# A graph layer on one Trainium2 core: four tiles of gathered rows fetched row by row on SyncE's queue

## The chip, the cores and the metric

One NeuronCore of a Trainium2 chip runs the whole program. The time is that of the device in microseconds, the median of several executions; the profile is one execution taken by the hardware profiler.

## What is computed

The reference is one residual layer of a graph network over 50000 nodes and 50000 edges, the edges sorted by destination:

```python
h = silu(edge_scalars @ fc_w1 / sqrt(8));  weight = h @ fc_w2 / sqrt(64)
f_s, f_v = lin1(xs, xv);  sc_s, sc_v = sc(xs, xv)          # on the nodes
gs, gv = f_s[edge_src], f_v[edge_src]                      # gather by source
edge_feat = concat(gs*ys*w1, sum(gv*yv)*w4, gs*yv*w2, gv*ys*w3)
mid = segment_sum(edge_feat, edge_dst) / sqrt(16)          # scatter by destination
angle = 0.1 * (mid_s @ lin3_w) / sqrt(96)
y = cos(angle) * (sc_s, sc_v) + sin(angle) * lin2(mid)
out = layernorm(x + y)
```

All values are float32. A node's row is 160 numbers, in the kernel 161 with the node's attribute in front (`ROWA` = 161, 644 bytes).

## The kernel before, in words

Edges are taken in 391 tiles of 128, two tiles (`j` = 0 and 1) to a pair, 196 pairs. There are three stages.

*Zeroing.* SyncE writes zeros over the accumulator `acc` in HBM with 50 DMAs of 644 KB (line 235), while GpSimd already gathers rows for the first 120 tiles (`2 * AHEAD`).

*Edges.* `gather(n)` (lines 315 to 330) is one indirect DMA on GpSimd: 128 rows of `xa`, or of `x_odd` for an odd tile, whose numbers stand in column `n` of `src_sb`, land in a ring `x_sb` of 48 pairs (`X_RING`). For the first tile of a pair it waits until the pair that had the slot has been transposed (`xt_ready`) and its attributes used (`q_done`), and until the previous pair on the same one of 16 semaphores has landed. TensorE transposes the rows of a pair (line 493, three transposes for a pair), multiplies, transposes the products and combines the edges of a tile that share a destination; ScalarE and VectorE copy and multiply between these steps. A combined tile goes into a ring of 48 pairs (`RING`), and `scatter(t)` (lines 332 to 343) adds its 128 rows to `acc` by one accumulating indirect DMA on GpSimd. It waits for the tile to be combined (`comb_copied`) and for the scatter two tiles before to have landed (`scattered[j]`), because rows of one destination may stand in tiles that follow each other.

The order on GpSimd is written out by hand (lines 345 to 357): 120 gathers, the wait for the zeroed accumulator, then steps of two tiles, in each of the first 186 steps one or two of the 271 gathers that are left, spread evenly, and then two scatters. The last 20 tiles (`TAIL` = 10) have scatters alone:

```python
left, over = edge_tiles - 2 * AHEAD, NT - 2 * TAIL
for t in range(0, NT, 2):
    if t < over:
        for n in range(t * left // over, (t + 2) * left // over):
            gather(2 * AHEAD + n)
    for u in range(t, min(t + 2, edge_tiles)):
        scatter(u)
```

SyncE has nothing to do in this stage until slots of the ring `x_sb` come free for good, since the node stage's first input lies in the same memory: `load_x_last` (line 252) first waits for pair 151, `load_x` (line 260) then loads groups as later pairs are done.

*Nodes.* When all scatters have landed, SyncE loads `acc` in batches (line 274), and 98 groups of four tiles go through self connection, rotation by the angle, and layer norm; SyncE stores each group (line 282).

Every engine that reads gathered rows calls `wait_gathered(eng, pair)` (line 99): TensorE before the transposes of line 493, VectorE before the multiplication of line 713.

Of the kernel before, what the change touches and what calls it, by code (L numbers as in the profile page):

```python
# [6 lines left out]
P = 128  # L7
NS, NV, MU = 64, 96, 32
ROW = NS + NV
ROWA = ROW + 1  # L10
# [6 lines left out]
X_RING = 48  # L17
GATHER_SEMS = 16
AHEAD = 60
TAIL = 10  # L20
# [6 lines left out]
LOADED = 3  # L27
STAGED = 4
Y_RING = 18
EPS = 1e-5  # L30
NEIGHBORS = 16.0

# [17 lines left out]
        eng.wait_ge(sem, count)  # L50


def gnn_program(nc, edge_tiles, xa, x_odd, x_last, src, dst, dst_rows, ea4, ea8t, constants, acc, out):
    fp32, i32, u16 = mybir.dt.float32, mybir.dt.int32, mybir.dt.uint16
    ALU, ACT = mybir.AluOpType, mybir.ActivationFunctionType
    NT = dst.shape[1]
    NPAIR = NT // 2
    NG = NT // G
    NODES = NT * P
# [22 lines left out]
    def group_rows(t, s):  # L82

        b, i = LOAD_OF[s]
        return batch_rows(t, b)[:, i * G:(i + 1) * G, :]

    def wait_gathered(eng, pair):

        tiles = len(range(2 * pair, min(2 * pair + 2, edge_tiles)))
        eng.wait_ge(gathered[pair % GATHER_SEMS], pair // GATHER_SEMS * 32 + tiles * 16)  # L90

    def wait_x(eng, b):

# [5 lines left out]
    with ExitStack() as ctx:  # L99
        def sb(name, shape, dt=fp32):  # L100
            return ctx.enter_context(nc.sbuf_tensor(name, shape, dt))
# [4 lines left out]
        def sem(name):  # L106
            return ctx.enter_context(nc.semaphore(name))
# [22 lines left out]
        CS_COLUMNS = LOADED * BATCH * G * ROWA  # L130
        shared = sb("shared", [P, CS_COLUMNS + Y_RING * G * ROW])
        cs_sb = shared[:, 0:CS_COLUMNS].rearrange("p (b j c) -> p b j c", b=LOADED, c=ROWA)
        y_sb = shared[:, CS_COLUMNS:CS_COLUMNS + Y_RING * G * ROW].rearrange("p (s j c) -> p s j c", s=Y_RING, c=ROW)
        at = 0
# [27 lines left out]
        x_sb = x_shared[:, 0:X_RING * 2 * ROWA].rearrange("p (s c) -> p s c", s=X_RING)  # L162
# [34 lines left out]
        prep = sem("prep")  # L197
        weights_scaled = sem("weights_scaled")
        gathered = [sem(f"gathered{s}") for s in range(GATHER_SEMS)]
        src_in = sem("src_in")  # L200
        e8_in = [sem(f"e8_in{s}") for s in range(ROUNDS)]
        dstrow_in = [sem(f"dstrow_in{s}") for s in range(ROUNDS)]
        scattered = [sem(f"scattered{j}") for j in range(2)]
        xt_ready, z_ready, f_ready, w_ready = sem("xt_ready"), sem("z_ready"), sem("f_ready"), sem("w_ready")
# [3 lines left out]
        q_done, prod_done, feat_done = sem("q_done"), sem("prod_done"), sem("feat_done")  # L208
# [18 lines left out]
        @block.sync  # L227
        def _(sp):

            sp.dma_start(src_sb[:, :], src).then_inc(src_in, 16)  # L230
            sp.dma_start(constants_sb[:, :], constants).then_inc(consts, 16)
            sp.wait_ge(zeroed_tile, 1)
            for c in range(ZEROS):
                wait(sp, acc_zeroed[c % ZEROING], c // ZEROING * 16)
                sp.dma_start(acc_z[c, :, :], zeros[:, :]).then_inc(acc_zeroed[c % ZEROING], 16)
            for z in range(ZEROING):
                sp.wait_ge(acc_zeroed[z], 16 * len(range(z, ZEROS, ZEROING)))

            def ring_free(columns):

                pairs = min(NPAIR, NPAIR - X_RING + -(-columns // (2 * ROWA)))
                sp.wait_ge(xt_ready, pairs)
                sp.wait_ge(q_done, pairs)

            def load_x_last(b):
                g, count = BATCHES[b]
                if b < LOADED:
                    ring_free((b + 1) * BATCH * G * (ROW - P))
                else:
                    over, groups = BATCHES[b - LOADED]  # L250
                    sp.wait_ge(xnt_ready, over + groups)
                sp.dma_start(xl_sb[:, b % LOADED, 0:count * P], batch_rows(x_last, b).rearrange("p j c -> p (j c)")
                             ).then_inc(xl_in[b % LOADED], 16)

            def load_x(b):
                g, count = BATCHES[b]
                if b < LOADED:
                    for i in range(count):
                        ring_free(XL_COLUMNS + (b * BATCH + i + 1) * G * ROWA)
                        sp.dma_start(xn_sb[:, b, i * G:(i + 1) * G, :], batch_rows(xa, b)[:, i * G:(i + 1) * G, :]  # L260
                                     ).then_inc(xn_in[b], 16)
                else:
                    over, groups = BATCHES[b - LOADED]
                    sp.wait_ge(x_added, over + groups)
                    sp.wait_ge(xnt_ready, over + groups)
                    sp.wait_ge(triga_done, b - LOADED + 1)
                    sp.dma_start(xn_sb[:, b % LOADED, 0:count * G, :], batch_rows(xa, b)).then_inc(xn_in[b % LOADED], 16)

            def load_acc(b):
                g, count = BATCHES[b]  # L270
                if b >= LOADED:
                    over, groups = BATCHES[b - LOADED]
                    sp.wait_ge(y_done, over + groups)
                sp.dma_start(cs_sb[:, b % LOADED, 0:count * G, :], batch_rows(acc, b)).then_inc(acc_in[b % LOADED], 16)

            def store(s):
                sp.wait_ge(norm_done, s + 1)
                if s >= TAIL_FIRST:
                    sp.wait_ge(norm_pool, s + 1 - TAIL_FIRST)
                if s >= TAIL_MIDDLE:  # L280
                    sp.wait_ge(norm_dve, s + 1 - TAIL_MIDDLE)
                sp.dma_start(group_rows(out, s), y_sb[:, s % Y_RING, :, :]).then_inc(stored[s % Y_RING], 16)

            for b in range(LOADED):
                load_x_last(b)
            for b in range(LOADED):
                load_x(b)
            for j in range(2):
                sp.wait_ge(scattered[j], 16 * len(range(j, edge_tiles, 2)))
            sp.wait_ge(comb_copied, NT)  # L290
            for b in range(LOADED):
                load_acc(b)
            stores = 0
            for b in range(LOADED, NB):
                load_x(b)
                load_x_last(b)
                load_acc(b)
                g, count = BATCHES[b - 1]
                while stores < g - BATCH - 5:
                    store(stores)  # L300
                    stores += 1
            for s in range(stores, NG):
                if s != NG - 2:
                    store(s)
            for s in range(Y_RING):
                sp.wait_ge(stored[s], 16 * len(range(s, NG, Y_RING)))

        @block.gpsimd
        def _(pool):
# [7 lines left out]
            def gather(n):  # L317

                g, j = n // 2, n % 2
                sem_at, slot = g % GATHER_SEMS, x_slot(g)  # L320
                if j == 0:
                    if g >= X_RING:
                        pool.wait_ge(xt_ready, g - X_RING + 1)
                        pool.wait_ge(q_done, g - X_RING + 1)
                    if g >= GATHER_SEMS:
                        pool.wait_ge(gathered[sem_at], g // GATHER_SEMS * 32)
                pool.indirect_dma_start(  # L327
                    out=x_sb[:, slot, j * ROWA:(j + 1) * ROWA], out_offset=None, in_=(xa, x_odd)[j],
                    in_offset=bass.IndirectOffsetOnAxis(ap=src_sb[:, n:n + 1], axis=0),
                ).then_inc(gathered[sem_at], 16)  # L330
# [12 lines left out]
                ).then_inc(scattered[j], 16)  # L343

            pool.wait_ge(src_in, 16)
            for n in range(2 * AHEAD):
                gather(n)
            for z in range(ZEROING):
                pool.wait_ge(acc_zeroed[z], 16 * len(range(z, ZEROS, ZEROING)))

            left, over = edge_tiles - 2 * AHEAD, NT - 2 * TAIL
            for t in range(0, NT, 2):
                if t < over:
                    for n in range(t * left // over, (t + 2) * left // over):
                        gather(2 * AHEAD + n)
                for u in range(t, min(t + 2, edge_tiles)):
                    scatter(u)

# [51 lines left out]
            for g in range(NG):  # L410
                b, i = LOAD_OF[g]
# [536 lines left out]
def layouts(x, src, dst, edge_attr_4, edge_attr_8, node_vec1, sc_w0, sc_w1, lin1_w0, lin1_w1, fc_w1,  # L948
            fc_w2, lin2_w0, lin2_w1, lin3_w, tiles, edge_tiles):

    n, e = x.shape[0], src.shape[0]
    rows = tiles * P
    f32 = np.float32
    xa = np.zeros((rows, ROWA), f32)
# [9 lines left out]
    src_p, dst_p = by_tile(src.astype(np.int32), 0), by_tile(dst.astype(np.int32), n)  # L964
    ea4, ea8 = by_tile(edge_attr_4, 0), by_tile(edge_attr_8, 0)
# [30 lines left out]
    def two_tiles(w):  # L996
# [18 lines left out]
    constants = np.concatenate([np.pad(values[name], ((0, P - shape[0]), (0, 0)))  # L1015
                                for name, shape in CONSTANTS.items()], axis=1)
# [4 lines left out]

        "x_last": np.ascontiguousarray(xa[:, 1 + P:]),
        "src": src_p,
        "dst": dst_p,
        "dst_rows": np.ascontiguousarray(np.ascontiguousarray(np.concatenate([dst_p.T, np.full((1, P), -1, np.int32)])).view(np.uint16)[:, ::2]),
        "ea4": ea4,
# [26 lines left out]
```

## Time and profile before

| | us |
|---|---|
| median of 3 executions | 1568.81 |
| lowest, highest | 1567.88, 1571.60 |
| span of the profiled execution | 1569.3 |
| GpSimd busy | 1288.7 (82%) |
| TensorE busy | 1271.9 (81%) |
| VectorE busy | 932.0 (59%) |
| ScalarE busy | 816.3 (52%) |

The profiled execution has no time of its own beside its span; the span is 0.5 us above the median of the three. Busy time leaves out register, semaphore and DMA-issuing instructions; GpSimd's indirect DMAs are counted, since there the engine itself makes the descriptors. A gap is the time in which an engine was idle before an instruction, and the name behind it is what ended last before the instruction began; "issue" means that nothing which the profile shows was waited for. The queue of an engine is written with a q (SPq is SyncE's).

### The profile page before, as it was taken

How to read it: one execution, taken by the hardware profiler on the slowest of the kernel's cores; microseconds unless marked ns; L12 is line 12 of the kernel's file. 1: busy time of each engine (PE TensorE's matmuls, PEld its weight loads, DVE VectorE, ACT ScalarE, POOL GpSimd, SP SyncE). 2: the span in 40 equal slices, each digit the busy share in tenths (PEclk: the TensorE clock that was granted, in tenths of full speed). 3: DMA queues.
4: the chain of work that ended last, by engine and by line, in shares of the span. 5: the costliest groups of instructions: out<-in, count | busy, mean ns of one | idle time of the engine just before them, and what ended most of it. 6: DMA issues, size and time to landing. Idle time of an engine off the chain costs nothing. (4 is left out here: it accounts for less than half of the span.)

```text
span 1569.3 us, 28908 instructions
## 1 busy us (share of the span) xinstructions
PE 1271.9 (81%) x8524; PEld 1122.5 (72%) x8524; DVE 932.0 (59%) x4681; ACT 816.3 (52%) x1877; POOL 1288.7 (82%) x1052
## 2 busy tenths in 40 slices
PE   6999999999999677667777676777866829888884
PEld 5888888888888666666666666666765717777774
DVE  4777777777777444344444444444444508999998
ACT  3666666666666334333343333333333404888896
POOL 7777888888887788788887888888887769999997
PEclk9999999999999888888898888888787959999997
DMA  9993444444444444444444444445444557999984
GB/s 370 382 376 85 68 66 68 67 68 67 68 67 66 66 58 60 55 61 65 60 58 63 65 78 75 59 67 83 76 68 73 84 121 309 388 400 395 402 332 181
DMA packets 116153, 220.57 MB, mean 141 GB/s; under 512 B 17408, under 2 KB 77232, under 8 KB 112672
## 3 DMA queue, kind: packets, MB, share of 16 engines
q0 software_dynamic: 75072, 64.51, 30.2%
q1 hardware_dynamic: 29520, 136.82, 22.4%
q10 hardware_dynamic: 11408, 17.39, 4.2%
q8 instruction: 72, 1.18, 0.3%
q14 instruction: 81, 0.66, 0.1%
HBM read 121.34 MB, written 97.32 MB: 139 GB/s over the span
## 5 line engine op out<-in xcount | busy, mean ns | idle before, releaser
L340 POOL DMA_INDIRECT acc<-shared,row_sb x391 | 623.9, 1596 | 139.2 <-issue 104.7
L730 DVE TENSOR_TENSOR shared<-FPT,shared 128x192 f32<-128x192 f32 x196 | 70.1, 358 | 492.7 <-ACT shared L594 491.3
L493 PE MATMUL XTZ<-constants_sb,x_shared 128*128 128x128 f32 x588 | 120.2, 319 | 204.9 <-DMA x_shared<-x_odd,src_sb 204.6
L327 POOL DMA_INDIRECT x_shared<-xa,src_sb x196 | 200.0, 1020 | 60.1 <-issue 42.1
L327 POOL DMA_INDIRECT x_shared<-x_odd,src_sb x195 | 197.4, 1013 | 59.4 <-issue 36.9
L493 PEld LDWEIGHTS XTZ<-constants_sb,x_shared 128*128 128x128 f32 x588 | 67.7, 154 | 233.3 <-DMA x_shared<-x_odd,src_sb 216.9
L602 ACT COPY shared<-XTZ 128x384 f32<-128x384 f32 x196 | 93.7, 478 | 261.5 <-PE XTZ L493 261.1
L452 PE MATMUL OC<-constants_sb,shared 128*128 128x193 f32 x784 | 225.7, 373 | 0.0
L435 PE MATMUL OC<-shared 128*128 128x161 f32 x784 | 197.2, 336 | 2.8 <-ACT shared L566 2.1
L566 ACT ACTIVATE shared<-OC,is_last 128x161 f32<-128x161 f32 x392 | 155.0, 395 | 69.1 <-PE OC L439 31.0
L439 PE MATMUL OC<-shared 128*128 128x161 f32 x782 | 187.9, 325 | 0.0
L581 ACT COPY shared<-OC 128x386 f32<-128x386 f32 x196 | 94.3, 481 | 169.2 <-PE OC L454 167.8
L702 DVE SCALAR_TENSOR_TENSOR shared<-dstrow_sb,dst_f,constants_sb 128x256 f32<-128x256 uint16 x392 | 173.7, 480 | 0.0
L632 ACT ACTIVATE shared<-shared,shift,rstd_mean 128x160 f32<-128x160 f32 x361 | 158.4, 514 | 17.2 <-DVE shift L875 17.2
L454 PEld LDWEIGHTS OC<-constants_sb,shared 128*128 128x128 f32 x784 | 160.8, 217 | 0.0
L481 PE MATMUL W<-constants_sb,shared 64*128 64x192 f32 x784 | 157.9, 351 | 0.0
L454 PE MATMUL OC<-constants_sb,shared 128*128 128x97 f32 x784 | 156.2, 285 | 0.0
L439 PEld LDWEIGHTS OC<-shared 128*128 128x128 f32 x782 | 144.3, 212 | 0.0
L452 PEld LDWEIGHTS OC<-constants_sb,shared 128*128 128x128 f32 x784 | 143.3, 219 | 0.0
L472 PE MATMUL FPT<-constants_sb,shared 128*128 128x160 f32 x784 | 141.0, 303 | 0.6 <-ACT shared L602 0.6
L435 PEld LDWEIGHTS OC<-shared 128*128 128x128 f32 x784 | 134.2, 214 | 4.3 <-issue 1.8
L395 POOL TENSOR_TENSOR shared<-shared,x_shared 128x640 f32<-128x640 f32 x98 | 129.4, 1321 | 0.0
(92 smaller groups left out, 2697.5 us busy)
## 6 DMA issues: line engine op xcount, KB each, us to landing
acc<-xnt_zeros SPq DMA_DIRECT2D x50, 644.0 KB, 6.6
out<-shared SPq DMA_DIRECT2D x97, 320.0 KB, 10.1
shared<-acc SPq DMA_DIRECT2D x13, 2254.0 KB, 16.1
x_shared<-xa SPq DMA_DIRECT2D x12, 2254.0 KB, 11.1
dstrow_sb<-dst_rows ACTq DMA_DIRECT2D x49, 288.0 KB, 3.8
acc<-shared,row_sb POOLq DMA_INDIRECT x391
x_shared<-x_last SPq DMA_DIRECT2D x13, 448.0 KB, 11.5
x_shared<-xa SPq DMA_DIRECT2D x14, 322.0 KB, 3.2
```

The lines of the kernel that those rows point to most:

```text
L327: pool.indirect_dma_start(out=x_sb[:, slot, j * ROWA:(j + 1) * ROWA], out_offset=None, in_=(xa, x_odd)[j], in_offset=bass.IndirectOffsetOn ...
L340: pool.indirect_dma_start(out=acc, out_offset=bass.IndirectOffsetOnAxis(ap=row_sb[:, t:t + 1], axis=0), in_=comb_sb[:, k % RING, j, :], in ...
L435: last = nc.tensor.matmul(out_rows, same_sb[:, e % SLOTS, j, 0:P], feat_sb[:, e % SLOTS, j, 0:ROWA], start=True, stop=t == 0)
L439: last = nc.tensor.matmul(out_rows, same_sb[:, b % SLOTS, i, P:2 * P], comb_sb[:, b % RING, i, :], start=False, stop=True)
L452: nc.tensor.matmul(OUT[:, o:o + OUTW], pt_sb[:, d % 2, (2 + j) * P:(3 + j) * P], lin2_b_sb[:, :], start=True, stop=False)
L454: last = nc.tensor.matmul(OUT[:, o + NV:o + OUTW], pt_sb[:, d % 2, j * P:(j + 1) * P], lin2_a_sb[:, :], start=False, stop=True)
L472: nc.tensor.matmul(F[:, j * ROW:(j + 1) * ROW], xt_sb[:, k % 2, j * P:(j + 1) * P], lin1_a_sb[:, :], start=j == 0, stop=False)
L481: last = nc.tensor.matmul(W[:, j, 0:NW], h_sb[j * NS:(j + 1) * NS, k % 2, :], fc_w2_sb[j * NS:(j + 1) * NS, :], start=True, stop=True)
L493: last = nc.tensor.transpose(XT[:, b * P:(b + 1) * P], x_sb[:, x_slot(a), column:column + P], ident_sb[:, :])
L566: nc.scalar.activation(comb_sb[:, e % RING, j, :], COMB[:, j * ROWA:(j + 1) * ROWA], ACT.Copy, scale=is_last[:, t:t + 1]).then_inc(comb_co ...
L632: last = nc.scalar.activation(y[:, j, :], y[:, j, :], ACT.Identity, bias=shift[:, k % STAGED, n:n + 1], scale=rstd_mean[:, k % STAGED, 0, ...
L702: last = nc.vector.scalar_tensor_tensor(same_sb[:, d % SLOTS, j, :], dstrow_sb[:, chunk % ROUNDS, r:r + 2, :].rearrange("p b e -> p (b e)" ...
```

## The change

Tiles 150, 221, 292 and 363 are no longer gathered by GpSimd. SyncE fetches each with 128 DMAs of one row, between the zeroing of `acc` and the loads for the node stage. The row numbers come from a new input `src_rows` in HBM, sixteen of them into registers by one load, and each DMA takes its source address from a register. SyncE waits for the slot of the pair as GpSimd would. The DMAs count up one of two new semaphores, `fetched`, for which `wait_gathered` waits as well. GpSimd's list `own` holds the other 387 tiles: 120 ahead, and 267 in place of 271 spread over the same 186 steps.

```diff
+FETCHED = (150, 221, 292, 363)
+LOAD_REGS = 16
...
+    def gathered_up_to(pair):
+
+        return 16 * sum(n < edge_tiles and n not in FETCHED
+                        for g in range(pair % GATHER_SEMS, pair + 1, GATHER_SEMS) for n in (2 * g, 2 * g + 1))
+
     def wait_gathered(eng, pair):
 
-        tiles = len(range(2 * pair, min(2 * pair + 2, edge_tiles)))
-        eng.wait_ge(gathered[pair % GATHER_SEMS], pair // GATHER_SEMS * 32 + tiles * 16)
+        eng.wait_ge(gathered[pair % GATHER_SEMS], gathered_up_to(pair))
+        for i, n in enumerate(FETCHED):
+            if n // 2 == pair:
+                eng.wait_ge(fetched[i % 2], (i // 2 + 1) * P * 16)
...
+            def fetch(i):
+
+                n = FETCHED[i]
+                g, j = n // 2, n % 2
+                sp.wait_ge(xt_ready, g - X_RING + 1)
+                sp.wait_ge(q_done, g - X_RING + 1)
+                for first in range(0, P, LOAD_REGS):
+                    rows = nc.values_load_multi_w_load_instructions(
+                        src_rows[i:i + 1, first:first + LOAD_REGS], engines=[mybir.EngineType.SP],
+                        min_val=0, max_val=NODES - 1, skip_runtime_bounds_check_because="an edge's source is a node of the graph")[1]
+                    for r, row in enumerate(rows):
+                        p = first + r
+                        sp.dma_start(x_sb[p:p + 1, x_slot(g), j * ROWA:(j + 1) * ROWA], (xa, x_odd)[j][bass.ds(row, 1), :]
+                                     ).then_inc(fetched[i % 2], 16)
+
+            for i in range(len(FETCHED)):
+                fetch(i)
...
-                if j == 0:
+                if j == 0 or n - 1 in FETCHED:
...
-            for n in range(2 * AHEAD):
+            own = [n for n in range(edge_tiles) if n not in FETCHED]
+            for n in own[:2 * AHEAD]:
                 gather(n)
...
-            left, over = edge_tiles - 2 * AHEAD, NT - 2 * TAIL
+            left, over = len(own) - 2 * AHEAD, NT - 2 * TAIL
             for t in range(0, NT, 2):
                 if t < over:
                     for n in range(t * left // over, (t + 2) * left // over):
-                        gather(2 * AHEAD + n)
+                        gather(own[2 * AHEAD + n])
```

On GpSimd, around tile 150, the order before reads as follows. `x_shared<-xa` is the gather of an even tile, `x_shared<-x_odd` of an odd one, `acc<-shared` a scatter; tile 150 is row 203 (it is the one of its pair that waits for `gathered11`) and 151 is row 204.

```order
196 L327 DMA x_shared<-x_odd,src_sb 128x161
197 L327 DMA x_shared<-xa,src_sb 128x161 [waits gathered10,q_done,xt_ready]
198 L340 DMA acc<-shared,row_sb 51200x161 [waits scattered0,comb_copied,row_done]
199 L340 DMA acc<-shared,row_sb 51200x161 [waits scattered1,comb_copied]
200 L327 DMA x_shared<-x_odd,src_sb 128x161
201 L340 DMA acc<-shared,row_sb 51200x161 [waits scattered0,comb_copied,row_done]
202 L340 DMA acc<-shared,row_sb 51200x161 [waits scattered1,comb_copied]
203 L327 DMA x_shared<-xa,src_sb 128x161 [waits gathered11,q_done,xt_ready]
204 L327 DMA x_shared<-x_odd,src_sb 128x161
205 L340 DMA acc<-shared,row_sb 51200x161 [waits scattered0,comb_copied,row_done]
```

The same place with the change:

```order
196 L355 DMA x_shared<-x_odd,src_sb 128x161
197 L368 DMA acc<-shared,row_sb 51200x161 [waits scattered0,comb_copied,row_done]
198 L368 DMA acc<-shared,row_sb 51200x161 [waits scattered1,comb_copied]
199 L355 DMA x_shared<-xa,src_sb 128x161 [waits gathered10,q_done,xt_ready]
200 L355 DMA x_shared<-x_odd,src_sb 128x161
201 L368 DMA acc<-shared,row_sb 51200x161 [waits scattered0,comb_copied,row_done]
202 L368 DMA acc<-shared,row_sb 51200x161 [waits scattered1,comb_copied]
203 L355 DMA x_shared<-x_odd,src_sb 128x161 [waits gathered11,q_done,xt_ready]
204 L368 DMA acc<-shared,row_sb 51200x161 [waits scattered0,comb_copied,row_done]
205 L368 DMA acc<-shared,row_sb 51200x161 [waits scattered1,comb_copied]
```

Tile 150's gather is gone, the waits of its pair have passed to tile 151, and the step has one gather where it had two. Tile 148 comes one step later than before; all other gathers keep within one step of their old place, and the last gather stays in the last step that has any.

On SyncE's queue, behind the zeroing, there stood before the first load for the node stage:

```order
50 L235 DMA acc<-xnt_zeros 128x1288 [waits acc_zeroed0]
51 L235 DMA acc<-xnt_zeros 128x1288 [waits acc_zeroed1]
52 L252 DMA x_shared<-x_last 128x256 [waits xt_ready,acc_zeroed2,q_done,acc_zeroed1,acc_zeroed0]
53 L252 DMA x_shared<-x_last 128x640 [waits q_done,xt_ready]
```

With the change, at that place (TENSOR_LOAD fills registers, first with the address, then with the indices; ISA is the register arithmetic for one row's address):

```order
51 L245 DMA acc<-xnt_zeros 128x1288 [waits acc_zeroed1]
52 L256 TENSOR_LOAD src_rows_ptr [waits xt_ready,acc_zeroed2,q_done,acc_zeroed1,acc_zeroed0]
53 L256 TENSOR_LOAD src_rows
54 L261 ISA
55 L261 DMA x_shared<-xa 1x161
56 L261 ISA
```

The pair of the last two rows repeats, 16 times behind each pair of loads and 512 times in all; the first load for the node stage now stands some 1120 rows further down the queue.

## Rows read from the trace of the kernel before

**Rows 1.** Page: GB/s of all DMAs in 40 slices of 39 us
```profile
GB/s 370 382 376 85 68 66 68 67 68 67 68 67 66 66 58 60 55 61 65 60 58 63 65 78 75 59 67 83 76 68 73 84 121 309 388 400 395 402 332 181
```

**Rows 2.** By stage: length, busy us (instructions) of PE, PEld, DVE, ACT, POOL; clock
```profile
153.00:1240.00 1087.00, 882.11 (x5792) 791.78 (x5793) 574.60 (x2988) 502.36 (x1159) 877.93 (x647) 0.89 0.46 67
1240.00:1283.00 43.00, 23.17 (x132) 19.59 (x130) 10.26 (x54) 10.24 (x23) 29.37 (x19) 0.73 0.45 53
```

**Rows 3.** Waits of TensorE, whole run: us, times, longest
```profile
PE XTZ L493 <- DMA x_shared<-x_odd,src_sb: 204.6, 60, 6.8
```

**Rows 4.** GpSimd in order of time: start, duration, instruction, idle before
```profile
1214.92 1.58 POOL L340 DMA_INDIRECT acc<-shared,row_sb  x1 [0.30 <-issue]
1216.81 1.02 POOL L327 DMA_INDIRECT x_shared<-x_odd,src_sb  x1 [0.30 <-DMA acc<-shared,row_sb]
1218.14 1.58 POOL L340 DMA_INDIRECT acc<-shared,row_sb  x1 [0.30 <-issue]
```

**Rows 5.** Page: groups of GpSimd's instructions: busy, mean ns, idle before
```profile
L340 POOL DMA_INDIRECT acc<-shared,row_sb x391 | 623.9, 1596 | 139.2 <-issue 104.7
L327 POOL DMA_INDIRECT x_shared<-xa,src_sb x196 | 200.0, 1020 | 60.1 <-issue 42.1
L327 POOL DMA_INDIRECT x_shared<-x_odd,src_sb x195 | 197.4, 1013 | 59.4 <-issue 36.9
```

**Rows 6.** The scatters-only tail and what follows it, in order of time
```profile
1264.62 1.55 POOL L340 DMA_INDIRECT acc<-shared,row_sb  x1 [0.83 <-DMA acc<-shared,row_sb]
...
1268.80 1.55 POOL L340 DMA_INDIRECT acc<-shared,row_sb  x1 [0.77 <-DMA acc<-shared,row_sb]
...
1281.59 1.55 POOL L340 DMA_INDIRECT acc<-shared,row_sb  x1 [0.94 <-DMA acc<-shared,row_sb]
1285.06 1.27 SPq L274 DMA_DIRECT2D shared<-acc  x3
```

**Rows 7.** Waits of GpSimd: first 153 to 1240 us, then 1240 to 1284
```profile
POOL acc L340 <- DMA acc<-shared,row_sb: 14.1, 15, 2.5
...
POOL acc L340 <- DMA acc<-shared,row_sb: 8.6, 8, 2.2
POOL acc L340 <- ACT shared L566: 2.9, 4, 1.0
```

**Rows 8.** SyncE's queue in order of time, 860 to 1300 us
```profile
884.37 49.53 SPq L252 DMA_DIRECT2D x_shared<-x_last  x3
948.50 298.08 SPq L260 DMA_DIRECT2D x_shared<-xa  x14
...
1298.74 0.33 SPq L267 DMA_DIRECT2D x_shared<-xa  x1
```

**Rows 9.** DMA issues: count, KB each, us to landing
```profile
x_shared<-x_last SPq DMA_DIRECT2D x1, 128.0 KB, 2.2
```

**Rows 10.** Line 493 by stretch: transposes (three to a pair) since the start
```profile
0.00:145.00 145.00, 16.39 (x84) 9.27 (x84) 1.00 0.87 321
0.00:488.00 488.00, 55.23 (x297) 31.33 (x297) 1.00 0.58 143
0.00:750.00 750.00, 78.01 (x402) 44.10 (x402) 0.95 0.53 115
0.00:1125.00 1125.00, 110.18 (x543) 62.04 (x543) 0.91 0.51 99
```

**Rows 11.** In order of time: SyncE's zeroing, and a gather in it
```profile
1.94 109.92 SPq L235 DMA_DIRECT2D acc<-xnt_zeros  x50
...
53.78 0.95 POOL L327 DMA_INDIRECT x_shared<-x_odd,src_sb  x1 [0.30 <-issue]
```

**Rows 12.** Page: DMA queue 0, on which indirect DMAs run
```profile
q0 software_dynamic: 75072, 64.51, 30.2%
```

**Rows 13.** Waits of GpSimd, first 700 to 900 us, then 900 to 1100
```profile
POOL acc L340 <- DMA acc<-shared,row_sb: 1.1, 1, 1.1
...
POOL acc L340 <- DMA acc<-shared,row_sb: 1.7, 2, 0.9
```

More of the change, by code:

```diff
@@ L50, in wait, with gnn_program @@
         eng.wait_ge(sem, count)
-def gnn_program(nc, edge_tiles, xa, x_odd, x_last, src, dst, dst_rows, ea4, ea8t, constants, acc, out):
+def gnn_program(nc, edge_tiles, xa, x_odd, x_last, src, src_rows, dst, dst_rows, ea4, ea8t, constants, acc, out):
     fp32, i32, u16 = mybir.dt.float32, mybir.dt.int32, mybir.dt.uint16
@@ L199, in gnn_program @@
         gathered = [sem(f"gathered{s}") for s in range(GATHER_SEMS)]
+        fetched = [sem(f"fetched{s}") for s in range(2)]
         src_in = sem("src_in")
@@ L325, in gather @@
                     if g >= GATHER_SEMS:
-                        pool.wait_ge(gathered[sem_at], g // GATHER_SEMS * 32)
+                        pool.wait_ge(gathered[sem_at], gathered_up_to(g - GATHER_SEMS))
                 pool.indirect_dma_start(
@@ L1023, in layouts @@
         "src": src_p,
+        "src_rows": np.ascontiguousarray(src_p.T[list(FETCHED)]),
         "dst": dst_p,
```

## The prediction

> **What bounds the kernel now.** I read the slices first, then busy time by stage, then GpSimd's own instructions in order, then its waits. The slices show three stages [rows 1]: the rate of all DMAs is high while the accumulator is zeroed, low through the long edge stage, high again in the node stage. The stage table puts times on them [rows 2]: 120 gathers up to 153 us, gathers and scatters mixed to 1240, scatters alone to 1283, nodes to 1569. From 153 to 1240 TensorE is busy 882 of 1087 us. What it waits for in the whole run is 204.6 us of rows from the gathers [rows 3], so it is not the engine that sets the pace. GpSimd is: in order of time [rows 4] it shows one indirect DMA behind another with 0.30 us between, and no gap that another engine could fill. Over the run 391 scatters take 1.60 us each and 391 gathers 1.02 us each (the mean of the two rows), and the idle time before a gather is (60.1 + 59.4) / 391 = 0.31 us [rows 5]. Busy 878 us in the mixed stage [rows 2] and some 208 us of such gaps (647 instructions at 0.30 to 0.31, with the few longer waits) make up its 1087 us. The reader should see that "82% busy" for GpSimd is a saturated engine here: the 0.30 us is paid with every indirect DMA, released or not.
>
> The node stage cannot begin before the last scatter: SyncE's first accumulator load is issued at 1285.06, after a scatter that ran from 1281.59 to 1283.14 [rows 6]. So what GpSimd gains before 1240 moves everything behind it.
>
> **The change, part by part.**
>
> Four gathers leave GpSimd. Each is worth 1.02 + 0.31 = 1.32 us, all of it on the path: 4 x 1.32 = **-5.3 us**. The order printed above shows that tile 150's gather is gone and its neighbours stay within a place or so of where they were; the last gather is still one step before the scatters-only tail. So nothing else is late that was not late before.
>
> A step of two scatters with one gather gives a scatter's predecessor of the same parity 0.30 + 1.58 + 0.30 + 1.02 + 0.30 = 3.5 us to land; with two gathers, 4.8 us [rows 4]. In the tail, where nothing lies between but one scatter, the wait shows the landing itself: the scatter issued at 1264.62 leaves GpSimd at 1266.17, the next of its parity starts at 1268.80, 2.6 us later [rows 6]. So the margin in a one-gather step is 0.9 us. Sometimes it is missed: 14.1 us in 15 waits over the mixed stage [rows 7], 9.6 us beyond the usual 0.30, in 101 one-gather steps (2 x 186 - 271), 0.1 us each. The change makes four more such steps: **+0.4 us**. Against that, the next to last gather moves one step earlier, which may take back part of the waits for ScalarE in the tail, 2.9 us in 4, or 1.7 beyond the 0.30s [rows 7]: 0 to -1.7, I take **-0.4 us**.
>
> SyncE gets, for each tile, 128 row DMAs, each with one register instruction before it, and 8 blocks of two register loads (a pointer, then sixteen indices). An issue on its queue takes 0.33 us when nothing is waited for [rows 8]; the register instruction shows nowhere, and I put it between 0 and another 0.33. So a row costs 0.33 to 0.66 us, I take 0.4, nearest to the issue row itself. The register loads show nowhere either: below, two issues (0.7 us); above, two dependent trips at the 2.2 us that a small load takes to land [rows 9], 4.4 us, or 2.2 us for every register, 18 x 2.2 = 40 us. I take 4.4, since they read memory twice. A tile is then 128 x 0.4 + 8 x 4.4 = **86 us** of SyncE, beside GpSimd.
>
> Is there room? TensorE's transposes, three for a pair, date each event [rows 10]: 28 pairs are through at 145 us, 99 at 488 (4.8 us a pair), 134 at 750 (7.5 us), 181 at 1125 (8.0 us); between these I interpolate. Tile 150 may start after 28 pairs, 145 us, and is wanted after 75, 145 + 47 x 4.83 = 372 us. Tile 221: 63 pairs, 314 us; wanted after 110, 570. Tile 292: 99 pairs, 488; wanted after 146, 846. Tile 363: 134 pairs, 750; wanted after 181, 1125. Each has at least 227 us for its 86. SyncE sat waiting there in any case: its next issue is at 884.37 [rows 8], and tile 363 would be in by 836. So SyncE's work costs nothing at these prices.
>
> If SyncE works without a pause from 145 us, the last tile is in at 145 + 4T. TensorE can be late for pair 181: it has 14 more pairs to go, can do one in 4.8 us (71 pairs from 145 to 488), and is done in time if it starts by 1240 - 14 x 4.8 = 1173. That gives T = 257 us, **1.7 us a row** with the 35 us of loads. Tile 221 would then be late for its transposes at 570, but its scatter, the 221st, is at 153 + 110 x 5.84 = 795 us, so GpSimd would not feel it. This is the point from which SyncE decides.
>
> The Trainium skill, "DMA: Bandwidth & Descriptors", in its rules for kernel authors and its anatomy of a DMA, says to coalesce small transfers and gives about 2.0 us of fixed cost to each, most of it completion. If that fixed cost were paid one row after another, the estimate by that page would be 128 x 2.0 = 256 us and the loads on top, which passes the point above; if it only delays the landing, it changes nothing. The trace agrees with the second: issues of large loads follow each other after 0.3 to 0.4 us while each takes 2 us or more to land [rows 8, 9]. For the register loads the page "Runtime: NRT & Kernel Launch", section on instruction fetch, gives about 200 ns a register, by which a block would be some 3.6 us and a tile 80 us; no row here shows it.
>
> Does SyncE's traffic slow GpSimd? While SyncE zeroed the accumulator with nearly all DMA engines busy, a gather took 0.95 us, no more than the mean of 1.02 over the run [rows 5, 11]. Making descriptors is not slowed. What can be slowed is the landing of a scatter, with 0.9 us of margin in a one-gather step. Queue 0's packets take 30.2% x 16 x 1569.3 / 75072 = 0.10 us each [rows 12]. Six rows issued in 2.6 us, all on one DMA engine, would hold a scatter up by 0.6 us: inside the margin. Zero for the sum. The node stage's prefetch is a like load: 14 loads of 322 KB from 948 us on [rows 8]. Waits for a scatter's landing were 1.1 us in 700 to 900, before it, and 1.7 in 900 to 1100 [rows 13].
>
> **Sum:** 1569.3 - 5.3 + 0.4 - 0.4 = 1564.0 us against the profiled span. The three times shown are 1567.88, 1568.81 and 1571.60; the span lies 0.5 above their median, and 0.5 is the only thing around it that I can name. Against the median: **1563.5 us**, or 0.34% less. A measurement of this kernel can tell about 0.3%, 4.7 us, from no change, so the forecast lies 0.6 us beyond that line.
>
> **The rivals.**
>
> 1. *The landing of scatters is delayed and the gain is partly lost.* The four bursts last 4 x 86 = 344 us. A step takes 1087 / 186 = 5.84 us, so they hold 59 steps, and 105 in 186 of these have one gather: 33. If rows queue for 0.1 us beyond the margin, 3.3 us are lost: 1566.8, no change to tell. Against it stands [rows 13]; for it, that rows to one partition may all meet on one DMA engine, which the large loads do not. With 0.33 us a step the loss is 10.9 us and the time 1574.4. I give 21% to a loss of 0.6 to 10.0 us, and 3% to more, which is slower.
>
> 2. *SyncE's row DMAs do not overlap.* Place: the wait of TensorE's transposes for pair 181. Price: if a row occupies SyncE until it has landed, 2.2 us [rows 9], T = 128 x 2.2 + 35 = 317 us, tile 363 is in at 145 + 4 x 317 = 1413, 240 us after 1173: 1563.5 + 240 = 1804. It decides from 1.7 us a row; at 1.8 us the loss is 4 x 8 = 32 us. The same follows if every register of a load is its own trip (40 us a block, T = 371). Against it: the 0.33 us issues. This is the rival on the other side; 6%, as nothing in this trace has a register in an address. It is the page's rule of fixed costs, taken as serial.
>
> 3. *The gathers taken away were not the bound after all.* If TensorE or the tail kept the end where it is, the time would stay 1568.8. For it: scatters in the tail do wait, 8.6 us for landings [rows 7]. Against it: the tail begins behind the last gather, and 0.30 us gaps without a wait run up to it. 6%. That the change does not take the gathers out is excluded by the order.
>
> **How the numbers follow.** The mechanism as forecast has 64%. Its terms can move by about 1.5 us either way (0.1 us on each of the four gathers, none or all of the tail's 1.7), so 1562.0 to 1565.5, and the measurement by another 1.5. The 0.3% line, 1564.1, lies within this, 0.6 us above the middle: 45 points fall beyond it and 19 short of it. Faster 0.45, all from it. Same: 19, 21 of rival 1 and 6 of rival 3: 0.46. Slower: 3 of rival 1 and 6 of rival 2: 0.09. The range reaches from 1560.5, the low end less the measurement, to 1569.5, which holds rival 3 and most of rival 1; only rival 2 and the tail of rival 1 lie outside.
>
> **What would show it.** Right: GpSimd with 387 gathers and 391 scatters of unchanged length; the last scatter at about 1276 us instead of 1281.6; SyncE with row issues about 0.4 us apart and bursts of some 86 us that begin near 145, 313, 488 and 750 us; no new wait of TensorE or VectorE on fetched rows; the node stage as long as before. Rival 1: more than 14.1 us of waits for scatters' landings in the mixed stage, inside the bursts. Rival 2: row issues over 1.7 us apart, a long wait of the transposes near 1125 us, SyncE's x_last loads after 884. Rival 3: the last gather 5 us earlier, the last scatter not. The prediction is wrong if a burst lasts over 250 us or if the node stage begins no earlier than 1281.

## The result and the profile after

The changed kernel takes 1560.09 us (median of 6 executions, 1557.18 to 1561.87) against 1568.53 us before in the same comparison (6 executions). The ratio is 0.9939, with a 95% interval of 0.9926 to 0.9952: 0.61% or 9.6 us faster by the ratio, 8.4 us by the medians. Forecast were 5.3 us and a range down to 1560.5, so the direction was right, the size was not, and the median lies 0.4 us below the range.

The page of the changed kernel gives its span and the groups of GpSimd's indirect DMAs (busy, mean ns, idle before):

```profile
span 1556.4 us, 30545 instructions
L368 POOL DMA_INDIRECT acc<-shared,row_sb x391 | 621.5, 1589 | 135.5 <-issue 107.7
L355 POOL DMA_INDIRECT x_shared<-xa,src_sb x194 | 197.5, 1018 | 59.7 <-issue 37.2
L355 POOL DMA_INDIRECT x_shared<-x_odd,src_sb x193 | 195.8, 1014 | 58.8 <-issue 37.8
```

Against [rows 5], four gathers are gone (4.1 us of their time), the mean gather is what it was, and the scatters, of which none was removed, take 2.4 us less in sum and wait 3.7 us less.

SyncE's queue in order of time:

```profile
146.66 76.26 SPq L261 DMA_DIRECT2D x_shared<-xa  x128
315.23 76.42 SPq L261 DMA_DIRECT2D x_shared<-x_odd  x128
488.60 74.81 SPq L261 DMA_DIRECT2D x_shared<-xa  x128
749.90 75.54 SPq L261 DMA_DIRECT2D x_shared<-x_odd  x128
877.09 48.30 SPq L280 DMA_DIRECT2D x_shared<-x_last  x3
...
1273.78 1.28 SPq L302 DMA_DIRECT2D shared<-acc  x3
```

The four bursts begin where the freed slots were expected (145, 314, 488, 750 us). From a burst's first row to its last they take 75 to 76 us, and the first pair of register loads in front makes it 78 to 79, not 86. The first accumulator load is issued at 1273.78 instead of 1285.06 [rows 6]. The parts of a burst, by lines 256 and 261 (minimum, median and maximum in ns, then first and last start), and its first twelve rows:

```profile
L256 SPq TENSOR_LOAD <-src_rows_ptr x32: 937/1160/1767, 143.8 to 815.8; - x32
L256 SPq TENSOR_LOAD <-src_rows x32: 1668/1810/2347, 144.8 to 817.0; - x32
L261 SPq FUSED_REGOPS  x512: 37/37/46, 146.5 to 825.1; - x171
L261 SPq MOVE x_shared<-xa x256: 29/29/37, 146.6 to 563.1; - x128
L261 SPq DMA_DIRECT2D x_shared<-xa x256: 224/225/336, 146.7 to 563.2; - x128
```
```profile
146.66 5.33 SPq L261 DMA_DIRECT2D x_shared<-xa  x12
```

Twelve rows in 5.33 us are 0.44 us a row. 128 of them make 57 us of the 76, which leaves 20 us for the seven pairs of register loads inside the burst, 2.8 us a pair. The loads' own rows say nearly the same: 1.16 us for a pointer and 1.81 us for sixteen indices (medians), 3.0 us together.

Is a fetched tile ever late? Transposes since the start (line 522 of the changed kernel), three to a pair:

```profile
0.00:750.00 750.00, 77.69 (x402) 43.91 (x402) 0.95 0.54 115
0.00:843.00 843.00, 86.04 (x438) 48.60 (x438) 0.94 0.53 109
0.00:1115.00 1115.00, 109.61 (x540) 61.80 (x540) 0.91 0.51 100
```

Tile 292 has its last row issued at 563.4 and is wanted after 438 transposes, at 843; tile 363 has it at 825.4 and is wanted after 543, past 1115. The waits of TensorE name no fetched row.

The end of the edge stage on GpSimd, in order of time:

```profile
1224.38 0.98 POOL L355 DMA_INDIRECT x_shared<-xa,src_sb  x1 [0.30 <-issue]
...
1235.39 1.56 POOL L368 DMA_INDIRECT acc<-shared,row_sb  x1 [0.88 <-DMA acc<-shared,row_sb]
...
1270.41 1.56 POOL L368 DMA_INDIRECT acc<-shared,row_sb  x1 [0.80 <-DMA acc<-shared,row_sb]
```

The last gather starts at 1224.38 and the last scatter at 1270.41, 11.2 us before its place in [rows 6]; the node stage behind it lasts 286.0 instead of 287.7 us. The spans differ by 12.9 us, more than the medians. Most of the excess lies in which two executions were profiled: where an execution lists both, its time is 1.8 to 1.9 us above its span (2.2 in one of over 500). By that the one before took an estimated 1571.2 us, 2.7 above the median, and the one after (1558.31) lies 1.8 below its own. Without these 4.5 us, 8.4 are left.

### The profile page after: what moved, and what is told of

Read it like the earlier page. It is cut to its first block and busy times, and to the rows that moved or that the text cites. A ratio compares the mean times of both kernels' runs of the same rounds, so it can differ in the third digit from the quotient of the medians.

```text
span 1556.4 us, 30545 instructions
## 1 busy us (share of the span) xinstructions
PE 1261.2 (81%) x8524; PEld 1112.3 (71%) x8524; DVE 932.2 (60%) x4681; ACT 816.8 (52%) x1877; POOL 1282.4 (82%) x1048
## 3 DMA queue, kind: packets, MB, share of 16 engines
q1 hardware_dynamic: 30544, 137.16, 22.7%
## 5 line engine op out<-in xcount | busy, mean ns | idle before, releaser
L368 POOL DMA_INDIRECT acc<-shared,row_sb x391 | 621.5, 1589 | 135.5 <-issue 107.7
```

Of the source, the lines that this page charges most:

```text
L368: pool.indirect_dma_start(out=acc, out_offset=bass.IndirectOffsetOnAxis(ap=row_sb[:, t:t + 1], axis=0), in_=comb_sb[:, k % RING, j, :], in ...
```

## The experiments

Gains below are by the ratio of each kernel to the kernel before of the same comparison (5 to 24 executions on each side), times 1568.5. Brackets behind a ratio are its 95% interval; 0.001 of it is 1.6 us.

**The gathers removed, without SyncE's fetches.**

```diff
-            for i in range(len(FETCHED)):
-                fetch(i)
...
-        for i, n in enumerate(FETCHED):
-            if n // 2 == pair:
-                eng.wait_ge(fetched[i % 2], (i // 2 + 1) * P * 16)
```

> The kernel after the change without SyncE's fetches: the four gathers are simply gone, and tiles 150, 221, 292 and 363 are computed from what stood in their slots before. Theory A (only GpSimd's four instructions and the changed order count; SyncE's fetches cost nothing): the same as the changed kernel within 1.5 us, ratio to before about 0.994. Theory B (the fetches cost a little beside GpSimd, and dropping the gathers is worth even more than was measured): 2 us or more faster than the changed kernel. By the prediction's own term, 5.3 us, the ratio would be 0.9966.

Measured: 1559.21 us, ratio 0.994 (0.992 to 0.9959), 9.4 us faster. The interval is 6.4 to 12.5 us. The whole gain is there without SyncE's fetches, and it is the removal that is worth more than 5.3 us.

**The fetches added, with no gather removed.**

```diff
-            own = [n for n in range(edge_tiles) if n not in FETCHED]
+            own = list(range(edge_tiles))
...
-                        sp.dma_start(x_sb[p:p + 1, x_slot(g), j * ROWA:(j + 1) * ROWA], (xa, x_odd)[j][bass.ds(row, 1), :]
+                        sp.dma_start(scratch[p:p + 1, i, :], (xa, x_odd)[j][bass.ds(row, 1), :]
...
```

No engine waits for these rows before it computes; SyncE alone waits for them, behind the last burst.

> All 391 gathers stay on GpSimd in their old order, and SyncE fetches the four tiles besides, at the same moments, into a buffer that nobody reads. Theory A: ratio 1.000, within 0.001. Theory B (row DMAs delay landings of scatters): slower, by 0.1 us for each one-gather step in 300 us of bursts, 3 us or more, ratio 1.002 or above, with the waits for landings inside the bursts. If the row DMAs themselves brought the surplus (SyncE's accesses keep something awake, or the later place of its loads helps), it is faster than before, ratio 0.998 or below.

Measured: 1569.16 us, ratio 0.9998 (0.9984 to 1.0011). By the interval the fetches cost at most 1.7 us: the 3.3 us of rival 1 do not occur with four tiles, and a loss below 1.7 cannot be told from none.

**Four more gathers ahead, so that the steps carry 267.**

```diff
-AHEAD = 60
+AHEAD = 62
```

> The kernel before with 124 instead of 120 gathers ahead, so that 267 are spread over the 186 steps as in the changed kernel; no gather is removed. Theory P (the surplus of 3 to 4 us over the four gathers comes from the pattern of one-gather and two-gather steps): 3 to 4 us faster than before, ratio about 0.9977. Theory A proper (GpSimd's sum counts, whatever the order): no change, ratio 1.000 within 0.001.

Measured: 1567.91 us, ratio 1.000 (0.9984 to 1.0015). The steps are those of the changed kernel, and nothing is gained. That speaks against the pattern of steps as the cause by itself: the interval reaches to 2.5 us faster, and 3 to 4 were expected of it.

**Twelve tiles by SyncE.**

```diff
-FETCHED = (150, 221, 292, 363)
+FETCHED = (150, 171, 192, 213, 234, 255, 276, 297, 318, 339, 360, 379)
...
-        fetched = [sem(f"fetched{s}") for s in range(2)]
+        fetched = [sem(f"fetched{s}") for s in range(6)]
...
```

> Twelve tiles in place of four fetched by SyncE (150 to 379, 19 to 21 apart), six semaphores for them. At 76 us a tile, SyncE works from 145 to some 1057 us without a pause, each tile in before it is wanted. By 1.32 us a gather: 12 x 1.32 = 15.8 us faster than before, 1552.7, plus the surplus of 3 to 4 us if that is a constant of the changed order: 1549. If every tile is worth 2.2 us (8.9 / 4): 26 us, 1542. If SyncE's later loads for the node stage or the bursts cost something: above 1553.

Measured: 1553.28 us (1549.7 to 1558.86), ratio 0.9902 (0.9879 to 0.9925), 15.4 us (11.8 to 19.0): 1.28 us a gather, and no surplus on top.

**The changed kernel again** (no edit).

> The changed kernel once more, to narrow its gain. Theory N (the surplus over 5.3 us is the spread of few executions): the gain comes nearer to 5.3, a ratio of 0.9955 or above. Theory S (there is a real surplus of 3 to 4 us): ratio 0.994 again, within 0.001.

Measured: 1558.61 us, ratio 0.9941 (0.992 to 0.9962), 9.3 us. With the first comparison and the kernel without fetches that is three times 9.3 to 9.6. The surplus is not the spread of a few executions.

**Two, eight, and the dose without fetches.** Two and eight tiles are the edit above with (150, 291) and (150, 181, 212, 243, 274, 305, 336, 367); drop8 and drop12 leave out fetches and waits as the first experiment does.

> Two tiles (150, 291) fetched by SyncE, 389 gathers left on GpSimd. One step by period: a step with two gathers is 1.30 us longer than one with a single gather, so 2 x 1.30 = 2.6 us faster, ratio 0.9983. With a one-time surplus of 3 to 4 us: 6 us, 0.996.

> Eight tiles (150 to 367, 31 apart) fetched by SyncE. By 1.30 us a gather: 10.4 us faster, ratio 0.9934. With a one-time surplus: 14 us, 0.991. If the value of a tile is 2.2 us: 18 us, 0.989.

> The twelve gathers of the twelve-tile kernel gone from GpSimd and no fetches by SyncE (those twelve tiles are computed from what stood in their slots). Fetches free: the same as with fetches, ratio 0.990. If 48 tenths of SyncE's time in row DMAs cost something that four tiles do not show: 2 to 4 us faster than with fetches, ratio 0.988.

> The eight gathers of the eight-tile kernel gone, without SyncE's fetches (those eight tiles are computed from what stood in their slots). If fetches are free: 0.990 as with them. If SyncE's row DMAs cost 0.25 us a tile, as the pair of twelve-tile kernels allows (15.4 us with fetches, 18.2 without): 2 us faster than with them, ratio 0.9887.

```
gathers removed            2      4      8      12
1.32 us each               2.6    5.3    10.6   15.8
measured, with fetches     3.3    9.6    15.5   15.4
measured, without fetches         9.4    17.7   18.2
half of a 95% interval     1.8    2 to 3 3      3.5
```

Neither 1.32 us a gather nor 1.32 plus one constant fits well: the surplus is 0.7, 4, 5 to 7, and -0.4 to 2.4 us. Of eight and twelve tiles the fetches themselves seem to cost 2.2 and 2.8 us, the order of size that rival 1 named, but the intervals overlap.

**The kernel before against itself** (no edit).

> The kernel before against itself: what the comparison makes of no change, and a second profile of it. Ratio 1.000 within 0.001 by every theory. Theory L (the surplus is fewer late landings of scatters): waits for landings beyond 0.3 us in one-gather steps near 8 us again, where the kernels with fewer gathers show 3 to 7.

Measured: 1568.52 us, ratio 0.9996 (0.9984 to 1.0007). Two sets of executions of one kernel differ by 0.6 us (2.5 us faster to 1.1 us slower by the interval). The second profile of the same kernel, the page's groups:

```profile
L340 POOL DMA_INDIRECT acc<-shared,row_sb x391 | 626.1, 1601 | 135.9 <-issue 107.1
L327 POOL DMA_INDIRECT x_shared<-xa,src_sb x196 | 202.7, 1034 | 60.2 <-issue 40.5
L327 POOL DMA_INDIRECT x_shared<-x_odd,src_sb x195 | 198.1, 1016 | 59.4 <-issue 40.8
```

Scatters' idle time is 135.9 us here, 139.2 in [rows 5], and 135.5 after the change. One profile each would have made 3.7 us of that; it is what two executions of one kernel differ by. No surplus of landings can be read from one profile of each kernel.

**Four gathers removed ahead of the first scatter.** Tiles 96, 103, 110, 117 in place of 150 to 363, no fetches, and

```diff
-AHEAD = 60
+AHEAD = 58
```

> Four gathers (tiles 96, 103, 110, 117) are gone from the 120 that run ahead of the first scatter, and the steps behind have one and two gathers exactly where the kernel before has them; those four tiles are computed from what stood in their slots. GpSimd's own price there is 0.95 + 0.30 = 1.25 us a gather, 5.0 us, ratio 0.9968. Theory P (the surplus over 1.3 us a gather lies in the pattern of the steps): 5.0 us and no more. Theory R (it goes with every gather that is removed, wherever it stood): 8 to 9 us, ratio 0.9945.

Measured: 1563.01 us, ratio 0.9961 (0.9947 to 0.9975), 6.1 us. Where a removal leaves the steps alone, a gather is worth 1.5 us, with an interval (3.9 to 8.3 us for four) that holds GpSimd's own price of 5.0 us (4 x 1.25, from the 0.95 us and the 0.30 us gap of [rows 11]) and not 9.4.

**The same gathers at other places in the steps.**

```diff
-                    for n in range(t * left // over, (t + 2) * left // over):
+                    for n in range((t * left + over // 2) // over, ((t + 2) * left + over // 2) // over):
```

> All 391 gathers, and as many steps with one and with two as before, but each 0.5 of a gather earlier, so that one-gather and two-gather steps stand elsewhere. Theory P: a change of 2 us or more either way, ratio off 1.000 by over 0.0013. Otherwise no change.

> The changed kernel with its 267 gathers each half a place earlier in the steps. Without a part of the pattern: 0.994 again. Theory P: anything from 0.993 to 0.998; with 5.3 us for the gathers and the 2.4 us that the same move brought to the kernel before, 0.9951.

Measured: before with this edit 1566.68 us, ratio 0.9985 (0.9975 to 0.9995), so that where gathers stand is worth 2.4 us (0.8 to 3.9) with none removed. The changed kernel with it: 1560.72 us, 0.9948 (0.9927 to 0.9968). Between the two lie 5.8 us.

**ScalarE's loads two pairs later.** These loads of destination rows (288 KB for four pairs) run beside the scatters.

```diff
-                    if (e + 1) % CHUNK == 0 and (e + 1) // CHUNK + 1 < CHUNKS and (e + 1) // CHUNK + 1 >= ROUNDS:
+                    if (e + 1) % CHUNK == 2 and (e + 1) // CHUNK + 1 < CHUNKS and (e + 1) // CHUNK + 1 >= ROUNDS:
                         load_rows((e + 1) // CHUNK + 1)
```

> The kernel before with ScalarE's loads of destination rows issued two pairs later, so that they meet other steps of GpSimd. Theory P (scatters land late, and indirect DMAs take longer, where such a load meets them, and the pattern decides how many): another time than before, by 1 to 3 us in either direction. Theory N (loads do not matter): 1.000 within 0.001.

> The changed kernel with the same shift of ScalarE's loads. If nothing depends on where the loads fall: 0.994 again. Theory P: the gain over the shifted kernel before is another one than 8.9 us, most likely nearer to the 5.3 us of four gathers; the ratio to the unshifted kernel before between 0.993 and 0.998.

Measured: 1570.21 us, 1.001 (0.9995 to 1.0026), and 1560.45 us, 0.9946 (0.9926 to 0.9966): 10 us between them. Another moment for the loads does not take the surplus away.

**Each such load twice**, the second into a buffer of its own:

```diff
+                if c >= ROUNDS:
+                    wait(act, again_in, (c - ROUNDS) * 16)
+                    act.dma_start(again[:, :, :], rows.to_broadcast([P, 2 * CHUNK + 1, P])).then_inc(again_in, 16)
...
```

> The kernel before with each of ScalarE's 47 later loads of destination rows issued a second time, into a buffer that nobody reads. Theory P: each load costs GpSimd some tenths of a us in late landings and longer indirect DMAs, so 47 more of them cost 3 to 15 us, ratio 1.002 to 1.010, and the waits of scatters for landings grow from the 5 to 10 us of before. If the loads do not matter: 1.000.

Measured: 1597.8 us, ratio 1.018 (1.0156 to 1.0204), 28 us slower, 0.6 us for each of the 47 extra loads, and more than expected. GpSimd's waits, whole run (us, times, longest), the page's group of scatters, and one of the waits in order of time with ScalarE's two loads ahead of it:

```profile
POOL acc L342 <- DMA acc<-shared,row_sb: 47.2, 37, 3.1
L342 POOL DMA_INDIRECT acc<-shared,row_sb x391 | 625.0, 1599 | 165.8 <-issue 96.6
```
```profile
412.61 1.62 POOL L342 DMA_INDIRECT acc<-shared,row_sb  x1 [0.31 <-issue]
413.42 0.34 ACTq L557 DMA_DIRECT2D dstrow_sb<-dst_rows  x1
413.80 0.45 ACTq L561 DMA_DIRECT2D again<-dst_rows  x1
414.53 1.58 POOL L342 DMA_INDIRECT acc<-shared,row_sb  x1 [0.30 <-issue]
416.42 1.02 POOL L329 DMA_INDIRECT x_shared<-x_odd,src_sb  x1 [0.30 <-issue]
420.57 1.60 POOL L342 DMA_INDIRECT acc<-shared,row_sb  x1 [3.13 <-DMA acc<-shared,row_sb]
```

Before, such waits were 22.7 us over the run (14.1 and 8.6 [rows 7]), so 24.5 of the 28 us are named so; the scatters' idle time as a whole rose from 139.2 us (135.9 in the second profile) to 165.8, their busy time did not. A load on another queue lets a scatter land late: the one at 412.61 leaves GpSimd at 414.23, and its successor of the same parity starts 6.3 us later, where the tail shows 2.6 [rows 6]. A step with one gather has 0.9 us to hide it. In the kernel without fetches one such wait follows a single load, in the same stretch:

```profile
412.05 1.87 POOL L363 DMA_INDIRECT acc<-shared,row_sb  x1 [0.30 <-issue]
412.83 0.35 ACTq L579 DMA_DIRECT2D dstrow_sb<-dst_rows  x1
...
415.55 1.58 POOL L363 DMA_INDIRECT acc<-shared,row_sb  x1 [0.30 <-issue]
419.43 1.56 POOL L363 DMA_INDIRECT acc<-shared,row_sb  x1 [2.31 <-DMA acc<-shared,row_sb]
```

Here the scatter at 412.05 leaves GpSimd at 413.92 and is waited for until 419.43, 5.5 us.

**Smaller loads.** 98 loads of 160 KB in place of 49 of 288 KB, some 11% more bytes, since each carries one tile of its neighbour:

```diff
-CHUNK = 4
+CHUNK = 2
```

> The kernel before with ScalarE's loads for two pairs at a time in place of four (98 loads of 160 KB for 49 of 288 KB, and the same for the small loads beside them). A scatter's landing is held up for a shorter time by each, and a one-gather step has 0.9 us to hide it. If the hold-up goes with the bytes of one load: fewer waits for landings than 9 to 12 us, and 2 to 5 us faster than before, ratio 0.997 to 0.999. If each load costs a fixed time, whatever its size: twice as many collisions, 3 to 8 us slower, 1.002 to 1.005.

> The same with the changed kernel. If the surplus over the four gathers' 5.3 us comes from those loads, it is 5.3 us faster than the kernel before with small loads; if it has nothing to do with them, 8.9 us.

Measured: 1569.26 us, 1.0007 (0.9995 to 1.0019), and 1562.32 us, 0.9965 (0.9951 to 0.9979): 6.6 us between them. Neither of the two outcomes expected for the kernel before came: loads of half the length neither gain 2 us nor cost 3. With them the four gathers are worth less than 9.4 us, though the interval of the difference (about 3 us either way) holds both values.

## Why the prediction was right or wrong

*The bound.* Right. GpSimd sets the end of the edge stage, and removing its instructions moves everything behind it; the node stage lasted 286.0 us behind the last scatter, as in the second profile of the kernel before (286.3).

*SyncE's work costs nothing.* Right for four tiles within the 1.7 us that fetch_scratch leaves open; drop4 shows the same gain without fetches. The row was put at 0.40 us and is 0.44; a pair of register loads at 4.4 and is 2.8; the tile at 86 and is 78 to 79 us. Rows overlap, so rival 2 never came near: its point was 257 us a tile. The Trainium skill, "Runtime: NRT & Kernel Launch" (instruction fetch mechanics), gives about 200 ns a register, an estimate of 3.6 us for eighteen. The trace shows less, and no fixed price a register: 1.16 us for the pointer, 1.81 us for sixteen indices. The Trainium skill, "DMA: Bandwidth & Descriptors" (anatomy of one DMA), fits its fixed cost of about 2.0 us to DMAs issued by GpSimd. On SyncE's queue no such cost is paid row after row: twelve rows are issued in 5.33 us.

*The step that failed is what the sum sets beside the four gathers: "nothing else is late that was not late before", scatters "of unchanged length", and +0.4 us for scatters' waits.* The prediction took 5.3 us for the whole effect of the removal; it measured 9.3 to 9.6 us in three comparisons. The price of the gathers themselves, 4 x 1.32, holds where it can be seen alone. From the first scatter to the first scatter of the tail, the sums of GpSimd's instructions and gaps are, as means over profiles (the gather ahead of the first scatter is left out):

```
                        391 or 387 gathers,      267 in the steps,    difference
                        271 in the steps (6)     four gone (5)
scatters                595.2 (594.2 to 596.1)   593.4 (591.5 to 595.3)   -1.8
gathers                 279.6                    275.3                    -4.3
idle before scatters    122.3 (121.3 to 123.9)   121.2 (119.9 to 122.6)   -1.1
idle before gathers      81.3                     80.0                    -1.3
sum                    1078.4                   1069.9                    -8.5
```

(Six: before, before_again, fetch_scratch, drop4_front, phase, late_before. Five: after, after_again, drop4, late_after, phase_after.) Gathers and their gaps give 5.6 us (5.1 without before_again, whose gathers are 3 us longer than those of the other five), as predicted. The other 2.9 us are in scatters that nobody touched: shorter by 5 ns each, and with fewer waits. The prediction had this with the other sign, +0.4 us for four more steps with a single gather.

The same profiles, sorted by kind of step, say where the 8.5 us lie (mean period of a step, and of the means of the profiles the lowest and highest; the last column is the mean scatter before):

```
                 before and like (6)          changed and like (5)         scatter
one gather       5.224 us (5.217 to 5.232)    5.207 us (5.193 to 5.223)    1.58 us
two gathers      6.550 us (6.539 to 6.586)    6.530 us (6.518 to 6.538)    1.62 us
steps of each    100 and 85                   104 and 81
```

In a step with two gathers a scatter takes 0.04 us longer and is idle for 0.30 us before it, against 0.35 in a step with one. With both, turning a step of two into a step of one is worth 1.33 us, four of them 5.3: the prediction's term, reached another way. The rest, 104 x 0.017 + 81 x 0.020 = 3.4 us, is that steps of the same kind are on average shorter in the changed kernels: it lies in all 185, not in the four that were changed. The groups lie close together, and one profile is one draw: single executions of the kernel before spread from 1564.66 to 1574.67 us in one set. The profiled executions were on average 0.9 us above the medians of their kernels in both groups (for the kernel before by the estimate above), so that choice does not make the difference.

*What moves the scatters is only partly settled.* Shown: gathers put elsewhere, none removed, change the time by 2.4 us (phase); a second load on ScalarE's queue can hold the next scatter up by as much as 2.8 us beyond the usual 0.30 (twice). So the time of this stage is the sum of GpSimd's instructions and gaps plus a few us of waits that depend on which transfers meet. The gain of the same four gathers is 9.4 and 10 us in two arrangements (as shipped, loads later) and 5.8 and 6.6 us in two others (gathers half a place earlier, small loads). Each of the last three has an interval of 3 to 4 us either way, so they do not prove that the arrangement makes the difference; they fit it, and the dose of two to twelve gathers, which rises unevenly, fits it too. Against it stands ahead62: the steps of the changed kernel without its gain. Its profile does show the shorter steps (5.213 and 6.523 us), but it is of the fastest of its twelve executions, 2.6 us below their median, and so proves nothing. Why this arrangement favours the changed kernel stays open: no run here shows what shortens the steps of the same kind.

*The comparison with the median.* The sum was made against a span of 1569.3 us, and I named 0.5 us as what lies around it. The time of an execution is 1.8 to 1.9 us above its span, so the profiled one lay some 2.7 us above the median. The forecast subtracted from the median and was not moved by it, but the rows of waits came from an execution that was above the middle.

*The range.* Its low end allowed 1.5 us for the terms and 1.5 for the measurement. What was missing is room for a change of either sign in everything behind the removed instruction, such as which transfers meet; the mixed stage's own irregular waits, 9.6 us in 15 places [rows 7], could have given its size.

*What beats both.* Eight tiles fetched by SyncE take 1552.57 us, ratio 0.9901 (0.9881 to 0.9921), 1.0% faster than before and 0.4% faster than the change. Twelve are no better, 1553.28.

## What to carry to other kernels

Where one engine issues indirect DMAs without a pause, add up its durations and gaps (0.3 us each here) and look there for the time. Rows fetched by an idle queue, 0.44 us each, cost at most 1.7 us for four tiles here, with each tile in before it was wanted; at eight and twelve tiles a cost of 2 to 3 us was not excluded. Price a removed instruction by the period of the step that it leaves, so that its neighbours' lengths and waits are in it. Any change of order can add or take a few us more where waits for landings depend on other queues' transfers, so give the range that much on both sides. Compare two profiles of the same kernel before reading anything into a difference of waits between two kernels.

## What was not expected of the hardware

Register-addressed row DMAs on SyncE follow each other every 0.44 us (225 ns for the DMA, 37 for the address, 29 for a move), and loading sixteen indices with their pointer takes 2.8 us. Loads of 288 KB on ScalarE's queue, when doubled, cost the kernel 0.6 us each, nearly all of it in waits for the landing of scatters. Twice as many loads of 160 KB in place of those of 288 KB cost the same within 3 us. A scatter is longer in a step with two gathers (1.62 us) than in one with a single gather (1.58 us); the difference is 0.03 to 0.05 us in every profile.
